# Another order of the two layers' products in the first of two expert mixtures

### What does this kernel compute?

```python
x = x + 0.5 * ffn(layernorm(x))          # the first mixture, where the change acts
x = x + state_space(layernorm(x))
x = x + 0.5 * ffn(layernorm(x))          # the second mixture, the same weights
# ... two channel mixings and a splat attention follow

def ffn(xf):
    logits = relu(xf @ Wr1 + br1) @ Wr2 + br2
    tg, ti = top_k(softmax(logits), 2); tg = softmax(tg / 2)
    out = silu(xf @ Ws1 + bs1) @ Ws2 + bs2              # the shared expert, q = 0
    for e in range(8):                                   # experts, q = 1 to 8
        h = silu(xf @ We1[e] + be1[e]) @ We2[e] + be2[e]
        out = out + sum(tg * (ti == e))[:, None] * h
    return out
```

### What does the change do?

In the first mixture the loop over pairs is replaced by a list of five steps. Each step does both pairs of some experts' first layers and then some experts' second layers: after four pairs expert 0; expert 2, then the second layer of 1; 3 and 4, then 2 and 3; 5 and 6, then 4 and 5; 7 and 8, then 6, 7 and 8. The turn of the gates stands ahead of the second layer of expert 2, the bias product ahead of that of expert 4. The lists of VectorE and ScalarE are the same as before, and so is the second mixture.

```diff
-AHEAD = (0,)
...
                 first(0)
                 logits(0)
-                for j in range(1, LOOKAHEAD):
+                for j in range(1, 4):
                     first(j)
-                for j in range(PAIRS):
-                    if j // 2 in AHEAD and j % 2:
-                        second(j // 2)
-                    if j + LOOKAHEAD < PAIRS:
-                        first(j + LOOKAHEAD)
-                    if j == WT_AT[0]:
+                for firsts, seconds in ORDER:
+                    for q in firsts:
+                        first(2 * q)
+                        first(2 * q + 1)
+                    if seconds[0] == TURN_AHEAD_OF:
                         turn_gates(0)
-                    if j == BIAS_MM_AT:
+                    if seconds[0] == BIAS_AHEAD_OF:
                         pe.wait_ge(wT_read, 1)
                         pe.wait_ge(logits_read, 1)
                         for t in range(TILES):
                             last = pe.matmul(tile(SF, t), tile(wT, t), ep("bias2_rows", Q), start=True, stop=True)
                         last.then_inc(f_bias_mm, 1)
-                    if j // 2 not in AHEAD and j % 2:
-                        second(j // 2)
+                    for q in seconds:
+                        second(q)
...
-WT_AT = [5, 3]
-BIAS_BEHIND, BIAS_MM_AT = 3, 9
+WT_AT = 3
+BIAS_BEHIND = 3
+ORDER = (((), (0,)), ((2,), (1,)), ((3, 4), (2, 3)), ((5, 6), (4, 5)), ((7, 8), (6, 7, 8)))
+TURN_AHEAD_OF, BIAS_AHEAD_OF = 2, 4
```

More of the change, by code:

```diff
@@ L1145, in mixture_second @@
                         first(j + LOOKAHEAD)
-                    if j == WT_AT[1]:
+                    if j == WT_AT:
                         turn_gates(1)
```

### What does the profiler show before the change?

The page is one execution under the profiler, slowest core; times in us unless marked ns, Lnnn a source line. Parts: engine busy times, 40 slices in busy tenths (PEclk is TensorE's granted clock), DMA queues, the critical chain, the costliest instruction groups (busy, mean ns, idle before and its releaser), DMA issues.

```text
span 100.2 us, 1969 instructions; the slowest of 8 cores (99.4 to 100.2 us)
## 1 busy us (share of the span) xinstructions
PE 93.0 (93%) x693; PEld 87.0 (87%) x693; DVE 73.8 (74%) x260; ACT 65.3 (65%) x142; POOL 7.5 (7%) x19
## 2 busy tenths in 40 slices
PE   5999999999999999999989999999999979878680
PEld 5997999999899998879978999999999958757470
DVE  5455767855498699867874995777999886883872
ACT  5156959645845681777447977877777658957760
POOL 1000000018000000038500000000000000000000
PEclk9999999999999999999999999999999999999998
DMA  2999999992000000000000000091000000000001
GB/s 62 152 263 309 314 319 331 339 335 92 0 3 7 0 0 0 0 0 7 0 0 0 0 3 7 13 292 65 0 0 0 7 0 0 0 0 0 0 3 52
DMA packets 2473, 7.45 MB, mean 74 GB/s; under 512 B 280, under 2 KB 800, under 8 KB 2336
## 3 DMA queue, kind: packets, MB, share of 16 engines
q1 hardware_dynamic: 2464, 7.33, 24.4%
HBM read 7.19 MB, written 0.14 MB: 73 GB/s over the span
## 4 chain that ended last, share of the span: by engine, by line
PE 84%; DVE 8%; ACT 3%; issue 2%; DVEq 0%
PE y L1041 15%; PE z L976 8%; PE z L978 8%; PE z L977 8%; PE y L963 5%; PE y L968 4%; PE z L984 4%; PE y L976 2%; PE y L977 2%; PE y L978 2%; DVE xh L538 2%; PE y L1136 2%; PE z L1071 1%; PE SA L999 1%; PE z L1206 1%
## 5 line engine op out<-in xcount | busy, mean ns | idle before, releaser
L400 ACT ACTIVATE hidden<-z,early_params 128x256 f32<-128x256 f32 x72 | 29.9, 471 | 14.3 <-PE z L978 13.4
L976 PE MATMUL z<-xT_hi,w_hi 128*128 128x256 f32 x64 | 19.1, 298 | 0.0
L978 PE MATMUL z<-xT_hi,w_lo 128*128 128x256 f32 x64 | 18.0, 281 | 0.0
L977 PE MATMUL z<-xT_lo,w_hi 128*128 128x256 f32 x64 | 18.0, 281 | 0.0
L1041 PE MATMUL y<-w_raw,hidden 128*128 128x128 f32 x136 | 16.6, 276 | 0.0
L1041 PEld LDWEIGHTS y<-w_raw,hidden 128*128 128x128 f32 x136 | 15.9, 192 | 0.2
L976 PEld LDWEIGHTS z<-xT_hi,w_hi 128*128 128x128 f32 x64 | 12.1, 189 | 0.2 <-issue 0.2
L977 PEld LDWEIGHTS z<-xT_lo,w_hi 128*128 128x128 f32 x64 | 12.1, 189 | 0.1
L978 PEld LDWEIGHTS z<-xT_hi,w_lo 128*128 128x128 f32 x64 | 12.1, 188 | 0.0
L715 DVE TENSOR_TENSOR h_lo<-hidden,h_hi 128x512 fp32r<-128x512 f32 x14 | 9.7, 690 | 2.0 <-ACT h_hi L428 1.8
L963 PE MATMUL y<-w_hi 128*128 128x256 f32 x54 | 7.8, 292 | 0.0
(11 more groups left out here) (244 smaller groups left out, 189.9 us busy)
## 6 DMA issues: line engine op xcount, KB each, us to landing
w_raw<-w SPq DMA_DIRECT2D x8, 512.0 KB, 10.7
side_params<-side SPq DMA_DIRECT2D x1, 1221.0 KB, 15.7
w_raw<-w SPq DMA_DIRECT2D x2, 256.0 KB, 5.2
w_bc<-w_rows SPq DMA_DIRECT2D x1, 512.0 KB, 4.4
w_bc<-w_rows SPq DMA_DIRECT2D x1, 384.0 KB, 5.0
early_params<-early SPq DMA_DIRECT2D x1, 171.0 KB, 2.5
x_res<-x SPq DMA_DIRECT2D x1, 128.0 KB, 2.8
out<-x_res SPq DMA_DIRECT2D x2, 64.0 KB, 1.5
```

The lines of the kernel that those rows point to most:

```text
L400: last = act.activation(h_of(q, i + n2), z[j % Z_BANKS][:, n2 * TOK:(n2 + 1) * TOK], ACT.Silu, bias=bias1(q, i + n2))
L976: pe.matmul(dst, hi, m_hi, start=start, stop=False)
L977: pe.matmul(dst, hi, m_lo, start=False, stop=False)
L978: return pe.matmul(dst, lo, m_hi, start=False, stop=stop)
```

### How fast was the old version?

| | |
|---|---|
| time, median of 3 runs | 102.02 us (101.84 to 102.1) |
| the profiled execution's own time | 101.97 us |
| its span, slowest core | 100.2 us |
| spans of the cores | 99.4 to 100.2 us |
| PE busy | 93.0 us (93%) |
| DVE busy | 73.8 us (74%) |
| ACT busy | 65.3 us (65%) |
| first layers of the first mixture, fp32r, on PE | 9.1 us to 35.2 us of the span, with the second layers between |
| granted clock of TensorE | 0.996 |

### What did the forecast say?

VectorE's closing block of the first mixture, not TensorE's end, was taken to release the next stage: 102.02 + 0.54 = 102.56 us, taken as 102.5 since a little may be hidden; range 101.9 to 102.9 us.

### Did it help?

The kernel now needs 1.0% more time.

The changed kernel took 103.06 us (median of 14 runs, 102.27 to 103.22), the kernel before 101.83 us beside it (14 runs): ratio 1.0103 (95% interval 1.0083 to 1.0123), slower by less than 2%. The 14 times stand on two levels: three at 102.27 to 102.33 us, eleven at 102.90 to 103.22 us.

The account below looks back on a forecast made before the run.

Parts of the forecast that it names:

- VectorE's block releases the next stage, not TensorE, and starts 0.54 us later: End of first mixture: the 3.39 us block from expert 6's addition starts 0.71 - 0.17 = 0.54 us later, delaying everything behind.
- work without a pause: End of first mixture: VectorE runs unbroken from the addition of expert 6 to the next normalization at 39.84.
- a saving of 0.17 us: First mixture, TensorE: two of three switches already saved before expert 6's products, taken off the block's 0.71 us delay.
- Three switches of number form fewer save TensorE 0.26 us: First mixture: plain second-layer to first-layer switches fall from seven to four, about 0.09 us each; TensorE ends 0.26 us earlier.
- The bursts of four pairs should not stall: First mixture: four first pairs in a row wait neither for the three z banks nor for weight splits; no cost.
- a way to be later: First mixture: a burst stalling on ScalarE or on a split would make the time later still; no size or own chance.

Follow-up runs that it names:

- The new end alone: Kernel before, with only the last first-layer pair moved ahead of the second layer of expert 6: 104.55 us, ratio 1.0043, on the lower-clock chip.
- the changed order without its new end: Changed kernel with the old order after the second layer of expert 5: 104.03 us, ratio 0.9986 at lower clock; 102.57 us, 1.0039 at full clock.

### Why was the prediction right in direction and in one of two causes, and too low?

The change made the kernel slower by 1.0% for two causes of like size, each shown by a run at full clock from which the other had been taken out. The first: the last first-layer pair now stands ahead of the second layer of expert 6, so VectorE's closing block (additions, a weight split, two low parts, then the normalization that releases the state space) ends 0.5 us later; with GpSimd's set-up held back until expert 6's weights are split, the changed kernel took 102.55 us, 1.0035 times the time before (102.08 us). The second: on some core of the eight, GpSimd's set-up products take the SBUF ports from VectorE while it splits the weights of expert 6, and TensorE, for which they are now made later, waits 0.5 us and ends the mixture 0.75 us late. The changed order with the last first-layer pair put back behind the second layer of expert 6 took 102.57 us (1.0039), and the whole change beside them 103.18 us (1.0085). On a struck core the two make 0.50 + 0.75 = 1.25 us; the medians of the kernels lie 1.23 us apart in the first comparison (103.06 and 101.83 us) and 1.10 us in this one.

- *VectorE's block releases the next stage, not TensorE, and starts 0.54 us later.* Right in mechanism. It started 0.69 us later and ended 0.50 us later, since short waits for TensorE inside it, which the prediction read as work without a pause, fell away. That 0.50 us is so near the 0.54 us predicted is luck: a saving of 0.17 us that did not come (below) and 0.19 us of waits that were overlooked cancel. The new end alone, on a chip with a lower clock in 16 to 30 us, measured 1.0043, and there taking 1.06 us of work out of the block of the changed kernel (with GpSimd held back) gave 0.9994, where GpSimd held back alone gave 1.0035.
- *Three switches of number form fewer save TensorE 0.26 us.* Wrong: nothing was saved, 29.81 us for the stage against 29.83. The switches did become fewer, but a second layer that follows another second layer does not run on without a gap. On core 1 of the changed kernel one of them takes 1.70 us by itself and two in a row take 3.49 us, 0.09 us more than twice that:

```profile
14.80 1.95 PE L1038 MATMUL y<-w_raw,hidden 128*128 128x128 f32 x16
16.50 0.36 PE L973 MATMUL z<-xT_hi,w_hi 128*128 128x256 f32 x1
...
19.63 3.74 PE L1038 MATMUL y<-w_raw,hidden 128*128 128x128 f32 x32
23.12 0.36 PE L973 MATMUL z<-xT_hi,w_hi 128*128 128x256 f32 x1
```

  So a second layer cost about 1.79 us either way: 3.49 - 1.70 ahead of another second layer, and 1.70 plus the 0.09 us by which the second product behind it is late ahead of a first layer. The 0.17 us that the prediction took off the delay of the block were therefore not there (0.69 instead of 0.54 us).
- *The bursts of four pairs should not stall on the z banks (the PSUM banks of the first-layer results) or on the weight splits.* This is the step that failed. For the banks it held. For the splits it was put at nothing without a margin worked out; a stall on one was named as a way to be later, without a price. In the kernel before, on the slowest core, the split of expert 6 ended at 23.46 us, some 1.3 us ahead of expert 6's first pair at 24.78:

```profile
22.75 0.71 DVE L633 TENSOR_TENSOR w_lo<-w_raw,w_hi 128x512 fp32r<-128x512 f32 x1
```

```profile
24.78 0.28 PE L976 MATMUL z<-xT_hi,w_hi 128*128 128x256 f32 x1
```

  Moving a pair of 0.71 us ahead of the second layer of expert 2, whose addition stands before that split in VectorE's list, left about 0.7 us: on core 3 of the changed kernel, which was not struck, the split ends at 24.01 us and the pair begins at 24.75. GpSimd's three products delay the split by up to 1.3 us on a core where they meet it; they start when the side parameters have been loaded. A delay of 1.3 us is more than the new margin, and in three kernels with the new order there a struck core waited 0.51 to 0.57 us and lost 0.75 to 0.81 us. The old margin was just enough for it: in a kernel with the old order around expert 6 a core had a cast of 1.66 us and no wait, though at a lower clock; at full clock such a case is in no trace. Holding GpSimd back (1.0035), and making the split of expert 6 ahead of another subtraction with GpSimd untouched (1.0029), both removed the loss. In the second the hits fell on that other subtraction, which nobody waits for in this mixture.
- *102.5 us, within 101.9 to 102.9.* The median was 103.06 us, 0.16 us above the top. Three runs of 14, at 102.27 to 102.33 us, are 0.4 to 0.5 us above the kernel before (101.83 us), which is the size of the first cause alone, and none of their cores is above 100.5 us, where every other run has at least one at 101.1 us or more. The predicted 102.5 us thus fits the kernel without the second cause. The time is that of the slowest of eight cores, so a collision that strikes one or a few of them sets most runs.

### What carries over to other kernels?

When an order is changed on a saturated engine, follow each helper engine's list to its last item: what it still has to do after the saturated engine's last delivery is what releases the next stage, and an item moved ahead of that delivery adds its length, less the pauses that the helper had (0.71 us of products became 0.50 us here). For each hand-over that is moved, compute the margin, and compare it with the longest duration that the producer can show, not with its mean. The trace of the old order may not hold that duration: before the change no core showed more than 0.52 us for this cast and 0.81 us for this subtraction, and the sign to go by was that GpSimd's three products began on several cores right where the split ended. A metric of the slowest of eight cores pays for the rare case nearly every time.

### What did the runs show of the hardware that was not expected?

- VectorE can lose the SBUF ports to several GpSimd instructions in a row, not only to one: a 0.42 us cast took 1.65 to 1.68 us and a 0.69 us subtraction up to 1.98 us, each until GpSimd's three products (1.29 us together) were over, though VectorE's instruction starts about 0.1 us ahead of them in the records. The Trainium skill (SBUF — State Buffer, "Who interferes with whom") says that whoever issues first gets the ports for the whole instruction and the other is fully blocked. The full block agrees; that the one with the earlier start wins is not what these records show on the struck cores (22.74 against 22.84 us on one, 23.34 against 23.48 on another). On core 4 of the changed kernel the other side lost, with nearly the same timing:

```profile
22.98 1.93 POOL L328 TENSOR_TENSOR conv_in<-side_params 128x128 f32<-128x128 f32 x3
```

```profile
22.88 0.42 DVE L628 CAST w_hi<-w_raw 128x512 fp32r<-128x512 f32 x1
23.34 0.83 DVE L630 TENSOR_TENSOR w_lo<-w_raw,w_hi 128x512 fp32r<-128x512 f32 x1
```

  What decides between the two was not tried, nor how the starts in the records relate to the order of issue.
- A lower granted clock can hide a loss: at 0.81 in 16 to 30 us the changed order without its new end cost nothing (0.9986), at full clock 0.4% (1.0039). On the struck cores TensorE lost 0.2 us at the lower clock and 0.81 us at the full one.
